# Last stage of a four-layer kernel: PE, ScalarE and VectorE issue the work of a slot in another order

**Trace summary.** The page is one execution under the profiler, slowest core; times in us unless marked ns, Lnnn a source line. Parts: engine busy times, 40 slices in busy tenths (PEclk is TensorE's granted clock), DMA queues, the critical chain, the costliest instruction groups (busy, mean ns, idle before and its releaser), DMA issues.

```text
span 973.1 us, 41262 instructions
## 1 busy us (share of the span) xinstructions
PE 843.2 (87%) x17202; PEld 692.3 (71%) x17202; DVE 707.3 (73%) x2177; ACT 629.1 (65%) x1300; POOL 72.9 (7%) x87
## 2 busy tenths in 40 slices
PE   6999669999999999999999798948767788888885
PEld 3444559999999999999999786924554556556553
DVE  2346457777777777777777588765979999999994
ACT  2545637666666666666665456338877788888886
POOL 0000000000000000000000000771000111111110
PEclk9999979999999999999999999969979999999999
DMA  8500000000000000000000014003000000000000
GB/s 332 205 1 1 2 1 4 4 2 0 0 0 0 0 0 0 0 0 0 0 1 4 3 65 145 2 1 130 1 1 2 2 23 22 22 11 22 22 23 33
DMA packets 10503, 26.39 MB, mean 27 GB/s; under 512 B 1088, under 2 KB 7488, under 8 KB 9280
## 3 DMA queue, kind: packets, MB, share of 16 engines
q1 hardware_dynamic: 10432, 25.38, 7.1%
HBM read 21.18 MB, written 4.19 MB: 26 GB/s over the span
## 4 chain that ended last, share of the span: by engine, by line
PE 35%; DVE 24%; ACT 15%; issue 10%; POOL 2%; DVEq 1%; DMA 1%; ACTq 1%; SPq 0%
PE bank L625 17%; PE bank L669 7%; PE bank L1705 3%; ACT area_x L1754 3%; PE bank L1183 2%; ACT area_s L1745 2%; DVE shi L820 2%; DVE h L817 2%; ACT area_s L707 2%; POOL h L1413 2%; ACT tc L714 2%; ACT area_x L1739 1%; DVE area_x L1823 1%; DVE area_x L845 1%; DVE res L862 1%
## 5 line engine op out<-in xcount | busy, mean ns | idle before, releaser
L625 PE MATMUL bank<-shi,area_h 128*128 128x64 f16 x4096 | 198.3, 194 | 8.7 <-DVE shi L820 8.6
L625 PE MATMUL bank<-area_x,area_w 128*128 (+1 forms) x6144 | 201.5, 193 | 4.7 <-issue 3.6
L625 PEld LDWEIGHTS bank<-shi,area_h 128*128 128x128 f16 x4096 | 188.1, 98 | 10.8 <-DVE shi L820 9.5
L625 PEld LDWEIGHTS bank<-area_x,area_w 128*128 128x128 f16 x6144 | 190.7, 98 | 6.1 <-issue 5.5
L707 ACT ACTIVATE area_s<-bank,tiny 128x256 f32<-128x256 f32 x256 | 107.0, 468 | 113.5 <-PE bank L625 112.2
L625 PE MATMUL bank<-slo,area_h 128*128 128x64 f16 x2048 | 137.7, 193 | 0.0
L625 PEld LDWEIGHTS bank<-slo,area_h 128*128 128x128 f16 x2048 | 125.5, 98 | 0.0
L669 PE MATMUL bank<-area_x,area_w 128*128 128x256 f16 x576 | 74.9, 282 | 21.0 <-DVE area_x L845 18.3
L817 DVE SCALAR_TENSOR_TENSOR h<-area_s,tc 128x128 f32 (+1 forms) x128 | 37.3, 291 | 59.2 <-ACT tc L714 59.2
L802 DVE SCALAR_TENSOR_TENSOR area_s<-area_s 128x128 f32<-128x128 f32 x128 | 36.8, 288 | 54.5 <-ACT area_s L707 54.5
L669 PEld LDWEIGHTS bank<-area_x,area_w 128*128 128x128 f16 x576 | 54.1, 101 | 31.2 <-DVE area_x L845 20.2
(11 more groups left out here) (260 smaller groups left out, 1674.4 us busy)
## 6 DMA issues: line engine op xcount, KB each, us to landing
h<-in_xt SPq DMA_DIRECT2D x8, 512.0 KB, 12.5
out_xt<-res SPq DMA_DIRECT2D x16, 256.0 KB, 2.5
area_w<-in_wqkv SPq DMA_DIRECT2D x1, 3072.0 KB, 11.1
area_x<-in_low SPq DMA_DIRECT2D x8, 256.0 KB, 11.8
h<-in_wh SPq DMA_DIRECT2D x2, 1024.0 KB, 14.6
h<-in_wx SPq DMA_DIRECT2D x2, 1024.0 KB, 15.6
area_s<-in_wsm SPq DMA_DIRECT2D x2, 768.0 KB, 8.1
area_h<-in_wo SPq DMA_DIRECT2D x1, 1024.0 KB, 11.1
```

Source lines behind the costliest of these rows:

```text
L625: mm = pe.matmul(gbank(l, s)[:, b * N:(b + 1) * N], w[:, k, b * P:(b + 1) * P], src(k), start=False, skip_group_check=True, stop=(last and ...
```

**Timings so far.**

| what | value |
| --- | --- |
| median of 3 runs | 973.68 us (973.18 to 975.51) |
| profiled execution: its own time | 974.91 us |
| profiled execution: span | 973.1 us |
| PE busy | 843.2 us (87%) |
| VectorE (DVE) busy | 707.3 us (73%) |
| ScalarE (ACT) busy | 629.1 us (65%) |
| granted PE clock, mean | 0.97 |
| last stage | from about 720 us to the end |

**Task.**

```python
# x: (64, 64, 256); L3_cond: a leaky gated recurrence over the 64 steps
def step(h, z_t):
    gate = sigmoid(h @ Wh.T + z_t @ Wz.T + b)
    h_new = tanh(h * leak + gate * z_t)
    return h_new, h_new
# L3_ffn: weights rounded to -1, 0, 1 and activations to 8 bits, INNER = 1024
y = bitlinear(silu(bitlinear(hs, w_gate)) * bitlinear(hs, w_up), w_down)
x = x + y          # bitlinear(x, w) = act_quant(x) @ weight_quant(w).T
```

**Patch.** PE: the transposes of the rounded tile (`f2_t`) go ahead of those of the new state (`f1_t`), and the second `zw_product` of a slot waits for `xqt` too. ScalarE: the second `silu` moves ahead of the `xqt` copy, `aqt_copy` 0 ahead of `scaled` 0, and `scaled` 1 from near the end of the slot to just behind the second `gate`. VectorE: `mixz` becomes two functions with the same two instructions, called one behind the other; the reduction of `bank[2]`, its scale and its reciprocal move ahead of the first `split`, the rounding `xq` ahead of the second `gated`, `ko` behind the second mix, and `largest` ahead of the second `split`. No instruction is added or taken out, only one wait.

```diff
@@ -1658,19 +1658,12 @@
                 par = i % 2 if par is None else par
                 st = tiles(i)
                 live = st["S"] is not None
+                f, c, a_, d = st["F1"], st["F2"], st["A"], st["F3"]
                 if live:
                     step(2 * i, 0)
                     zw_product(2 * i + 1, 1)
                 for g in listed(TURN, i, 0):
                     turned(pe, g)
-                f, c, a_, d = st["F1"], st["F2"], st["A"], st["F3"]
-                if f is not None:
-                    if c is not None:
-                        pe.wait_ge(sg("xq"), c + 1)
-                    pe.wait_ge(sg("h3"), 2 * f + 2)
-                    for k in range(KB):
-                        mm = pe.transpose(bank[2][:, k * P:(k + 1) * P], h3[1 - par][:, k], ident)
-                    mm.then_inc(sg("f1_t"), 1)
                 if c is not None:
                     if live:
                         pe.wait_ge(sg("tg3"), 2 * i + 1)
@@ -1679,6 +1672,13 @@
                         mm = pe.transpose(bankh[0][:, 2 * P + k * P:2 * P + (k + 1) * P],
                                           low_half(xq[par][:, k * P:(k + 1) * P]), identb[:])
                     mm.then_inc(sg("f2_t"), 1)
+                if f is not None:
+                    if c is not None:
+                        pe.wait_ge(sg("xq"), c + 1)
+                    pe.wait_ge(sg("h3"), 2 * f + 2)
+                    for k in range(KB):
+                        mm = pe.transpose(bank[2][:, k * P:(k + 1) * P], h3[1 - par][:, k], ident)
+                    mm.then_inc(sg("f1_t"), 1)
                 if a_ is not None:
                     if first(a_):
                         pe.wait_ge(sg("x3_done"), KB * (NT // 2))
@@ -1694,6 +1694,8 @@
                 if live:
                     step(2 * i + 1, 1)
                 if st["Z"] is not None:
+                    if c is not None:
+                        pe.wait_ge(sg("xqt"), c + 1)
                     zw_product(2 * i + 2, 0)
                 for g in listed(TURN, i, 1):
                     turned(pe, g)
@@ -1772,6 +1774,8 @@
                 splits = listed(SPLIT, i, 0)
                 for g in splits[:1]:
                     z_high(act, g)
+                if u is not None:
+                    silu(u, 1 - par, 1)
                 if c is not None:
                     act.wait_ge(sg("f2_t"), c + 1)
                     act.activation(xqt.rearrange("p k m -> p (k m)"), bankh[0][:, 2 * P:4 * P], ACT.Identity,
@@ -1782,17 +1786,17 @@
                     z_high(act, g)
                 for g in listed(NORM, i, 0):
                     normed(act, g)
-                if u is not None:
-                    silu(u, 1 - par, 1)
+                if a_ is not None:
+                    aqt_copy(a_, 1 - par, 0)
                 if q is not None:
                     scaled(q, par, 0)
-                if a_ is not None:
-                    aqt_copy(a_, 1 - par, 0)
                 if live:
                     gate(2 * i + 1, 1)
                 splits = listed(SPLIT, i, 1)
                 for g in splits[:1]:
                     z_high(act, g)
+                if q is not None:
+                    scaled(q, par, 1)
                 if a_ is not None:
                     aqt_copy(a_, 1 - par, 1)
                 if live:
@@ -1803,21 +1807,21 @@
                     normed(act, g)
                 if st["F3"] is not None:
                     down_scaled(i, par, st["F3"])
-                if q is not None:
-                    scaled(q, par, 1)
                 if c is not None:
                     silu(c, par, 0)
 
             l3_slots(act, slot)
 
         def l3_dve(dve):
-            def mixz(t):
+            def mix_gate(t):
 
                 if isinstance(t, int):
                     dve.wait_ge(sg("x3_done"), KB * groups_upto(t))
                 dve.wait_ge(sg("tg3"), t + 1)
                 dve.scalar_tensor_tensor(gz, tg3, 1.0, res[:, :, bass.ds(t * N, N)], ALU.add, ALU.mult)\
                    .then_inc(sg("pre4"), 1)
+
+            def mix_leak(t):
                 dve.wait_ge(sg("pre4"), 2 * t + 1)
                 dve.wait_ge(sg("hl"), t + 1)
                 dve.scalar_tensor_tensor(pre4, gz, 0.5, hl, ALU.mult, ALU.add).then_inc(sg("pre4"), 1)
@@ -1860,14 +1864,24 @@
                     dve.wait_ge(sg("q_own"), 3 * q + 1)
                     dve.tensor_scalar(qv, qmax, col(kap, q), EPS_Q, ALU.mult, ALU.max).then_inc(sg("q_own"), 1)
                 if live:
-                    mixz(2 * i)
+                    mix_gate(2 * i)
+                    mix_leak(2 * i)
                 if q is not None:
                     dve.wait_ge(sg("q_own"), 3 * q + 2)
                     dve.reciprocal(qr, qv).then_inc(sg("q_own"), 1)
-                    dve.tensor_scalar(col(ko, q), qv, winvo, None, ALU.mult).then_inc(sg("ko"), 1)
+                if f is not None:
+                    dve.wait_ge(sg("f1_t"), f + 1)
+                    dve.tensor_reduce(kmax, bank[2][:, 0:D], AX, ALU.max, apply_absolute_value=True)\
+                       .then_inc(sg("f1_own"), 1)
+                    dve.wait_ge(sg("f1_own"), 3 * f + 1)
+                    dve.tensor_scalar(ks, kmax, EPS_Q, 1.0 / 127.0, ALU.max, ALU.mult).then_inc(sg("f1_own"), 1)
+                if q is not None:
                     dve.wait_ge(sg("q_own"), 3 * q + 3)
                     dve.tensor_scalar(usc[:, par:par + 1], qr, col(kap, q), 127.0, ALU.mult, ALU.mult)\
                        .then_inc(sg("qs"), 1)
+                if f is not None:
+                    dve.wait_ge(sg("f1_own"), 3 * f + 2)
+                    dve.reciprocal(kr, ks).then_inc(sg("f1_own"), 1)
                 if live:
                     split(2 * i, par, 0)
                 for g in listed(TURN, i, 0):
@@ -1875,32 +1889,27 @@
                 for g in listed(SPLIT, i, 0):
                     z_low(dve, g)
                 if f is not None:
-                    dve.wait_ge(sg("f1_t"), f + 1)
-                    dve.tensor_reduce(kmax, bank[2][:, 0:D], AX, ALU.max, apply_absolute_value=True)\
-                       .then_inc(sg("f1_own"), 1)
+                    dve.wait_ge(sg("f1_own"), 3 * f + 3)
+                    dve.tensor_scalar(xq[1 - par], bank[2][:, 0:D], kr, ROUND, ALU.mult, ALU.add).then_inc(sg("xq"), 1)
                 if u is not None:
                     gated(u, 1 - par, 1)
                 if f is not None:
-                    dve.wait_ge(sg("f1_own"), 3 * f + 1)
-                    dve.tensor_scalar(ks, kmax, EPS_Q, 1.0 / 127.0, ALU.max, ALU.mult).then_inc(sg("f1_own"), 1)
-                if f is not None:
                     dve.wait_ge(sg("f1_own"), 3 * f + 2)
-                    dve.reciprocal(kr, ks).then_inc(sg("f1_own"), 1)
                     dve.tensor_scalar(gsc[:, 1 - par:2 - par], winv[:, 0:1], ks, None, ALU.mult)
                     dve.tensor_scalar(col(kap, f), winv[:, 1:2], ks, None, ALU.mult)
                 if live:
-                    mixz(2 * i + 1)
-                if f is not None:
-                    dve.wait_ge(sg("f1_own"), 3 * f + 3)
-                    dve.tensor_scalar(xq[1 - par], bank[2][:, 0:D], kr, ROUND, ALU.mult, ALU.add).then_inc(sg("xq"), 1)
+                    mix_gate(2 * i + 1)
+                    mix_leak(2 * i + 1)
+                if q is not None:
+                    dve.tensor_scalar(col(ko, q), qv, winvo, None, ALU.mult).then_inc(sg("ko"), 1)
+                if u is not None:
+                    largest(u, 1 - par)
                 if live:
                     split(2 * i + 1, par, 1)
                 for g in listed(TURN, i, 1):
                     back(dve, g)
                 for g in listed(SPLIT, i, 1):
                     z_low(dve, g)
-                if u is not None:
-                    largest(u, 1 - par)
 
             l3_slots(dve, slot)
```

**Predicted.** The prediction took DVE as the bound of the last stage's slot. Winning back 0.18 us a slot over some 27 full slots gives 4.9 us, 973.7 - 4.9 = 968.8 us; it predicted 969 us, range 961 to 978 us.

**Outcome.** New time over old: 0.9882, so faster.

| | before | after |
| --- | --- | --- |
| median | 974.6 us (4 runs) | 963.23 us (4 runs) |
| range | 973.18 to 977.22 us | 962.69 to 964.61 us |
| ratio after to before | | 0.9882, interval 0.9857 to 0.9908 |
| profiled execution: its own time, span | 974.91, 973.1 us | 964.61, 962.8 us |
| span to the first `mix_leak` (slot 0) | 717.2 us | 718.1 us |

The kernel is 1.2% faster. The last four rows are read from the starts of the 64 `mix_leak` instructions: all of the gain lies in the last stage, 12.4 us, of which 2.1 us go back ahead of it and behind it. Slots 5 to 30 take 181.7 us before and 169.1 us after; slots 1 to 4, where work of the stage before is interleaved, are 0.4 us longer together. The change adds two waits and not one: besides PE's for `xqt`, VectorE's list has a second wait for its own scale, ahead of the products that use it.

A forecast was written before the change was run, and what follows sets the result against it.

The forecast's parts named there:

- the long item that goes between `gate` and `state`: New ScalarE order: a long item fills the place between `gate` and `state` where ScalarE waited; no size of its own.
- the gate that the second mix then finds ready: ScalarE to DVE: one item leaves from ahead of the second `gate`, so the second mix should not wait; no own size.
- DVE bounds it: Last stage: DVE, busy 46.04 of 50 us, sets the slot, working about 6.43 us of each and idling 0.55 us.
- 0.32 us a slot: DVE's waits for others: 1.7 us ahead of the first mix instruction plus 0.6 us ahead of `gated`, in 7.16 slots.
- the forecast's 6.98 us: Slot length before the change, read from one `mix_leak` to the same one a slot later (870.38 to 877.36).
- the change leaves every instruction in place, so it can only win back idle time: DVE in the last stage: only waits for others can shrink; short gaps between dependent instructions stay.
- the term of 0.18 us a slot: DVE waiting won back: half to two thirds of 0.32 us a slot, over some 27 full slots, 4.9 us.
- The late splits: `kmax` and its scale precede the first `split`, `largest` (1213 ns) the second: steps reach PE 0.6 to 1.2 us later.
- slack that takes most of it: Before, second-step products waited behind output transposes ending at 875.42, `x4` began at 875.86; this swallows most of the delay.
- The other side: Late splits close a loop over PE; DVE waits at `x4` or `kmax`: 0.2 us a slot, 979.1 us; slower 0.25.

**Why the prediction was right or wrong.**

**The cause.** A slot is the period of the last stage: two steps of the recurrence and one piece each of the feed-forward part for older tiles. Before the change it was not closed by VectorE (DVE) but by a ring of waits through ScalarE, PE and VectorE: new state, second `silu`, `scaled`, `aqt_copy` and second gate on ScalarE, the down products on PE, from there every second slot the gate and up products and the output transposes on PE and `x4` (the addition to `res`) on VectorE, or again three ScalarE items, then `gated` (the product behind the silu), the mix (the two instructions behind each gate) on VectorE, and the next state. In it one ScalarE item, the second `silu`, stood between the new state and the second gate, while ScalarE sat idle 0.4 us and again 0.4 us shortly before that state, waiting for PE and for the mix. With this one item moved ahead of these waits and nothing else changed, the time from state to gate went from 2.16 to 1.61 us, the kernel took 965.0 us against 974.04 us (ratio 0.9905), and two slots 13.24 us in place of 14.05. The whole change took 963.23 us against 974.6 us (ratio 0.9882) and has two slots of 13.05 us. So this move is 0.81 of the 1.00 us that two slots became shorter; ScalarE's three moves together give 0.77 us. In time the intervals of the silu's move alone (0.9876 to 0.9934) and of the whole change (0.9857 to 0.9908) overlap.

**Direction.** Right: faster, by the waits that ScalarE's order takes away. The forecast named the long item that goes between `gate` and `state`, and the gate that the second mix then finds ready. Both are there: the 1.7 us ahead of the mixes and the 0.6 us ahead of `gated`, in 50 us, are gone from VectorE. What it had wrong is "DVE bounds it", concluded from the highest busy time. From 850 to 900 us the chain of waits of before lay 36% in ScalarE, 22% in PE and 14% in VectorE.

**Size.** The forecast was 969 us with a range down to 961, a gain of 4.9 us; measured were 963.23 us against 974.6 us, a gain of 11.4 us. The value lies inside the range, but not for the forecast's reasons: all of the 0.32 us a slot that it counted as waiting would give 8.6 us in 27 slots, and the low end of the range needs 12.7. The step that failed is "the change leaves every instruction in place, so it can only win back idle time", and with it the term of 0.18 us a slot. A slot became 0.50 us shorter (7.025 to 6.525 us; the forecast's 6.98 us is the shorter of the loop's two). Of this 0.22 us is idle time of VectorE, near the forecast's term, and 0.28 us is busy time, which the forecast had put at nothing. The two parts, in us a slot:

| | slot | DVE busy | DVE idle |
| --- | --- | --- | --- |
| before | 7.025 | 6.47 | 0.56 |
| silu moved alone | 6.62 | 6.37 | 0.25 |
| whole change | 6.525 | 6.19 | 0.34 |

First, the idle time ahead of the mix and of `gated`, 0.32 us a slot, was won back not by half or two thirds but all of it; 0.17 us a slot came back as a new gap at the loop's start. With the silu moved alone VectorE's idle time fell by 0.31 us. Second, busy time is not a floor. It is the time covered by records, and in these traces two instructions that do not wait for each other overlap in the records, while small dependent ones lie end to end. It fell by 0.10 us with the silu moved and by 0.28 us with the whole change. VectorE has 22 instructions a slot in both kernels; their durations add up to 7.56 us before and 7.50 us after, so 0.22 of the 0.28 us are more overlap (1.09 to 1.31 us) and the rest slightly shorter records. Three timelines of VectorE from the second `gated` to the second mix show both (L1844, L1848 `gated`; L1819, L1821 the mix; L1885, L1877 the scale; L1888, L1884 its reciprocal; L1831 the first half of `split`; all else small products).

The kernel before, 1.42 us from `gated` to mix, of which 0.25 us wait for ScalarE:

```profile
871.85 0.68 DVE L1844 TENSOR_TENSOR area_x<-area_x,bank 128x512 f32<-128x512 f32 x1
872.45 0.15 DVE L1885 TENSOR_SCALAR small<-small 128x1 f32<-128x1 f32 x1
872.63 0.16 DVE L1888 RECIPROCAL small<-small 128x1 f32<-128x1 f32 x1
872.71 0.19 DVE L1889 TENSOR_SCALAR area_x<-wst,small 128x1 f32<-128x1 f32 x1
872.82 0.20 DVE L1890 TENSOR_SCALAR area_x<-wst,small 128x1 f32 x1
873.27 0.29 DVE L1819 SCALAR_TENSOR_TENSOR area_x<-area_x,res 128x128 f32<-128x128 f32 x1 [0.25 <-ACT area_x L1728]
```

The silu moved alone, 1.12 us, the wait gone:

```profile
865.84 0.68 DVE L1844 TENSOR_TENSOR area_x<-area_x,bank 128x512 f32<-128x512 f32 x1
866.44 0.15 DVE L1885 TENSOR_SCALAR small<-small 128x1 f32<-128x1 f32 x1
866.62 0.16 DVE L1888 RECIPROCAL small<-small 128x1 f32<-128x1 f32 x1
866.70 0.19 DVE L1889 TENSOR_SCALAR area_x<-wst,small 128x1 f32<-128x1 f32 x1
866.81 0.20 DVE L1890 TENSOR_SCALAR area_x<-wst,small 128x1 f32 x1
866.96 0.29 DVE L1819 SCALAR_TENSOR_TENSOR area_x<-area_x,res 128x128 f32<-128x128 f32 x1
```

The whole change: 0.84 us from `gated` (866.03) to the mix (866.87), since the scale and its reciprocal were done earlier, alternating with a product of another tile:

```profile
864.87 0.15 DVE L1877 TENSOR_SCALAR small<-small 128x1 f32<-128x1 f32 x1
864.98 0.21 DVE L1880 TENSOR_SCALAR area_x<-small,area_x 128x1 f32<-128x1 f32 x1
865.11 0.15 DVE L1884 RECIPROCAL small<-small 128x1 f32<-128x1 f32 x1
865.18 0.21 DVE L1831 TENSOR_SCALAR area_x<-area_x 128x128 f16<-128x128 f32 x1
...
866.03 0.68 DVE L1848 TENSOR_TENSOR area_x<-area_x,bank 128x512 f32<-128x512 f32 x1
866.62 0.21 DVE L1898 TENSOR_SCALAR area_x<-wst,small 128x1 f32<-128x1 f32 x1
866.75 0.20 DVE L1899 TENSOR_SCALAR area_x<-wst,small 128x1 f32 x1
```

There the next one starts 0.11, 0.13 and 0.07 us behind the one before it, where the scale and the reciprocal alone took 0.18 us from start to start. The Trainium skill, page "Perfetto Trace Analysis", section "DVE / Act Engine Instruction (TENSOR_ADD, Activation, etc)", places the reported end of such an instruction at the acknowledged write, and lets the next begin its prefetch earlier, when execution ends; the trace agrees, with records that overlap by 0.04 to 0.09 us where no result is waited for.

**VectorE's order.** The forecast gave it a cost and no gain. Alone it gives nothing: 976.73 us against 975.08 us (interval of the ratio 0.9999 to 1.0032), as the ring over ScalarE stands. On top of ScalarE's order, which alone took 969.2 us (ratio 0.9938), it takes two slots from 13.28 to 13.05 us, and the kernel to 963.23 us (0.9882). Slots 5 to 30 give 3.8 of these 6 us, and the rest was not isolated. What changed between the two is who closes the slot: in the changed kernel 64% of the chain of waits from 850 to 900 us lie in VectorE, 4% in PE and 3% in ScalarE. A part of it (start us, us, what; L1842 is the reduction `largest`, L1831 the first half of `split`):

```profile
866.03 0.55 DVE area_x L1848
...
866.87 0.29 DVE area_x L1821
...
867.60 1.12 DVE small L1842
868.73 0.14 DVE area_x L1831
```

So "DVE bounds it" became true by the change, and only then did it pay to let VectorE's instructions overlap more.

**The late splits.** The forecast feared that the 1.2 us reduction ahead of the second `split` would bring each second step late to PE, by 0.6 to 1.2 us, with slack that takes most of it. The second `split` does start later, 1.46 us behind the mix (867.18 to 868.64) in place of 0.67 us (873.59 to 874.26), and no loss from it is seen. The forecast missed that the reduction fills a wait, as the rounding `xq` did in that place before: with the reduction put back at the slot's end, in a kernel with all the rest of the change, VectorE waited 0.35 us in each slot for the new state and the kernel took 972.28 us.

**The other side.** The forecast's way to a slower kernel was that the late splits close a ring over PE, the second gate and the output transposes, for 0.2 us more a slot. It did not show with the whole change; this ring is the one that closed every second slot before it, and the silu's move shortened it. A loss of that size came in another way, with one of ScalarE's other moves made alone, the second `scaled` half put behind the second gate: 981.35 us against 974.04 us, 0.2 us more a slot. There VectorE waits 2.5 us in 50 for the second state.

**PE's order.** Not weighed in the forecast, and no loss by that: with PE's order of before the changed kernel took 963.75 us.

What stays open is the order's cost outside the full slots. The time from the last mix to the end of the span grew from 29.6 to 30.9 us, and the first mix came 0.9 us later; neither was taken apart, and the first mix started anywhere from 713.2 to 718.1 us in kernels that are alike up to this stage.

**What to carry to other kernels.**

When several engines run in-order queues that feed each other, follow the chain of waits through one whole period before taking the busiest engine as the bound. A long item standing behind a short wait and ahead of an item that others need is worth moving into that wait: one such item gave 9.0 us by itself here, and the whole change 11.4. The engine with the most busy time need not be the one that closes the period, and it can become so once the ring is broken; then its own order starts to pay. And do not take its busy time as a floor for a reordering: small instructions that depend on each other lay end to end here, and placed between independent ones they took less of it.

**What was not expected of the hardware.**

Behind a loop's branch VectorE started late only where nothing long stood ahead of it. In the changed kernel two short instructions end the slot. Across the branch the next one, `x4`, starts 0.61 us behind the start of the last of them (868.89 to 869.50), in the middle of the loop 0.21 us (875.62 to 875.83); the slot with the branch takes 6.73 us and the other 6.32 us. In the gap the chain of waits names the line of the loop itself (L1586):

```profile
868.98 0.06 DVEq L1586
...
869.26 0.06 DVEq L1586
```

With the 1.2 us reduction put back as the last item of the slot, `x4` starts 1.13 us behind the reduction's start at both places (862.45 to 863.58, 869.24 to 870.37), and both slots take 6.79 us. The same was so in all eight kernels: an idle gap of 0.31 to 0.32 us behind the branch in the three with the reduction ahead of the second `split`, and none in the five with the reduction last. Equal slots do not follow from this: the kernel before takes 6.98 and 7.07 us, and with the silu moved alone 6.55 and 6.69 us, and what makes that difference was not taken apart. The Trainium skill, page "Advanced Engine Details and Errata", section "Control Flow Timing", gives about 108 ns for a compare and branch; the 0.41 us between the two slots here are well above that, and what else they hold is not shown.
